# Seven block products in place of eight for the last layer of tiles two to four

## The edit

In tiles two to four the last layer is computed by seven block products in the order P1, P2, P6, P7, P4, P5, P3. Each product is 64 matmuls: four runs of 16, one run for each of the same four PSUM banks. P1, P6 and P5 begin a fresh bank; the others accumulate on what the product before left there. ScalarE copies P1 to SBUF, VectorE takes the other results out of the banks with a sum or the scale or both, and GpSimd adds them to the residual rows. The activation sums for it are made by the same twenty VectorE operations as between the two hidden layers, now also after the second one. The four sums of weight quadrants are made by sixteen VectorE operations in groups 2, 4, 6 and 8 of the first hidden layer of tile two, from weights that are loaded for it, and are stored to DRAM for tiles two to four. These tiles load 28 weight units in place of 32. The assignment of cells is mirrored in tile three, so that the first weights of the next tile find free cells. The first layer of the next tile waits for each of the four banks separately. The first tile stays as it was (last_layer_0 has the old code). Left out below: the counts of the semaphores, which follow from the new order, and the same loops with renamed helpers.

```diff
+CELL = ({"a": (0, 1), "b": (2, 3), "c": (4, 5), "d": (6, 6), "e": (7, 7)},
+        {"a": (1, 0), "b": (3, 2), "c": (5, 4), "d": (7, 7), "e": (6, 6)})
+ORD = ((0, 2, 4, 7, 3, 1, 5, 6), (1, 3, 5, 6, 2, 0, 4, 7))
+PAR = (0, 0, 1, 0)
...
+W3_T = {"B11": 1, "T3": 3, "B21": 5, "B22": 6, "T2": 7, "T1": 0, "T4": 9}
+W3_PROD = ("P1", "P2", "P6", "P7", "P4", "P5", "P3")
+W3_X = {"P1": 1, "P2": 5, "P6": 7, "P7": 3, "P4": 9, "P5": 0, "P3": 6}
+W3_FRESH = ("P1", "P6", "P5")
...
+    xs4 = [place(f"xt{i}", DM, F32, slot_at(4, 4 * KB * i)) for i in range(4)]
+    w3t = place("w3sc", DM, F32, slot_at(2, 6 * KB))
+    s1w = [place(f"s1w{i}", HALF, F32, slot_at(2, 10 * KB + 2 * KB * i)) for i in range(3)] + [s1]
+    u2w = [place(f"u2w{i}", HALF, F32, slot_at(5, 2 * KB * i)) for i in range(4)]
+    u3w = [place(f"u3w{i}", HALF, F32, slot_at(5, 8 * KB + 2 * KB * i)) for i in range(4)]
+    rbw = [place(f"rbw{i}", DM, F32, slot_at(1 if i < 4 else 7, 4 * KB * (i % 4))) for i in range(8)]
+    tmpw = (u2, u3)
+    w3q = {n: place(f"w3q{n}", 2048, BF16, slot_at(7 + i, 12 * KB)) for i, n in enumerate(("A11", "A12", "A21", "A22"))}
...
     def load_w3(e, t, j):
...
+        if t == 0:
+            src = w3_b[j % 16]
+        else:
+            name, kc = W3_PROD[j // 4], j % 4
+            src = {"P1": w3_b[kc], "P2": w3_b[4 + kc], "P4": w3_b[12 + kc], "P7": w3_s[0, kc],
+                   "P6": w3_s[1, kc], "P5": w3_s[2, kc], "P3": w3_s[3, kc]}[name]
+        e.dma_start(cell_b[c][:], src).then_inc(w_in[c], 16)
...
+        def last_layer(t):
+            G = group(t, 1, 15)
+            e.wait_ge(mm_p, n_p(G, "P5"))
+            if t < NT - 1:
+                for c in range(4):
+                    x_load(t + 1, c)
+            e.wait_ge(mm_p, n_p(G, "P4"))
+            e.dma_start(w3t[:], rowcast(rows_d[3])).then_inc(w3s_in, 16)
+            for n, name in enumerate(W3_PROD):
+                for k in range(8 * n, 8 * n + 8):
+                    part = norm_part(t, k)
+                    if part is not None and part[1] == 1 and part[0] + 4 < NB:
+                        e.wait_ge(v_norm, n_norm(t + 1, part[0], 4))
+                        x_load(t + 1, part[0] + 4)
+                for kc in range(4):
+                    if n < 5:
+                        load_w3(e, t, 4 * n + 8 + kc)
+                    elif t < NT - 1:
+                        load_l1(e, t + 1, n - 5, kc)
+                if name in ("P1", "P6"):
+                    q = ("P1", "P6").index(name)
+                    e.wait_ge(mm_w, n_w7(t, name, 3))
+                    e.wait_ge(v_tsum, n_ts2(t, 1, ("T2", "T4")[q], 15))
+                    for i in range(4):
+                        c = q * 4 + i
+                        e.wait_ge(r_st[c % 2], 16 * (t * 4 + c // 2 + 1))
+                        e.dma_start(rbw[c][:], r_d[t * NB + c]).then_inc(rw_in[c], 16)
+                if name in ("P4", "P3"):
+                    for i in range(4):
+                        c = ("P4", "P3").index(name) * 4 + i
+                        e.wait_ge(g_fin, n_gf(t, name, i))
+                        out_row(t, c, rbw[c])
...
+                    if t == 1 and lay == 0 and g in (2, 4, 6, 8):
+                        e.wait_ge(v_q, 2 * g)
+                        for i, n in enumerate(("A21", "A22", "A11", "A12")):
+                            e.dma_start(w3_s[i, g // 2 - 1], w3q[n][:]).then_inc(q_st, 16)
+                        e.wait_ge(q_st, 32 * g)
+                    if t == 1 and lay == 0 and g in (0, 2, 4, 6):
+                        if g == 0:
+                            e.wait_ge(mm_1, n_1(t, 15, "P3", 1))
+                            e.wait_ge(g_l1, n_g1(t, 15, "H12"))
+                            for i in range(4):
+                                e.wait_ge(o_st[i], 32)
+                        for i, n in enumerate(("A11", "A12", "A21", "A22")):
+                            e.dma_start(w3q[n][:], w3_b[4 * i + g // 2]).then_inc(q_in, 16)
...
+        def last_layer(t):
+            G = group(t, 1, 15)
+            for n, name in enumerate(W3_PROD):
+                x = slot_b[W3_X[name]]
+                for i in range(4):
+                    bank = ps[W3BANK[i]]
+                    if name == "P1":
+                        e.wait_ge(a_out, n_out(G, ("C11", "C11", "C21", "C12")[i]))
+                    elif name == "P2":
+                        e.wait_ge(a_w3, 4 * (t - 1) + i + 1)
+                    else:
+                        e.wait_ge(v_fin, n_fin7(t, W3_PROD[n - 1], i))
+                    if i == 0:
+                        if name == "P2":
+                            e.wait_ge(a_out, n_out(G, "C21"))
+                        if name == "P3":
+                            e.wait_ge(a_out, n_out(G, "C12"))
+                        if name in ("P6", "P7", "P4", "P5"):
+                            e.wait_ge(v_tsum, n_ts2(t, 1, {"P6": "T2", "P7": "T3", "P4": "T4", "P5": "T1"}[name], 15))
+                    for k in range(NG):
+                        c = ord_of(t)[(4 * n + k // 4) % 8]
+                        if i == 0 and k % 4 == 0:
+                            e.wait_ge(w_in[c], 16 * n_cell_w3(t, 4 * n + k // 4))
+                        m = e.matmul(bank[:], x[:, k * HALF + i * 128:k * HALF + i * 128 + 128],
+                                     cell_b[c][:, k % 4 * HALF:(k % 4 + 1) * HALF],
+                                     start=(name in W3_FRESH and k == 0), stop=(k == NG - 1),
+                                     skip_group_check=True)
+                        if k == NG - 1 or (i == 3 and k % 4 == 3):
+                            m.then_inc(mm_w, 1)
+                        if k % 8 == 7:
+                            norm_tick(t, 8 * n + 2 * i + k // 8)
...
                     product1(0, 0, ca, 0, "00", "P1", True)
+                    if t > 0:
+                        e.wait_ge(v_fin, n_bank_w3(t - 1, 0))
...
+        def w3_sum(kc, n):
+            dst, x, y, op = (("A21", "A11", "A21", OP.subtract), ("A22", "A22", "A21", OP.subtract),
+                             ("A11", "A22", "A11", OP.add), ("A12", "A12", "A22", OP.subtract))[n]
+            if n == 0:
+                e.wait_ge(q_in, 64 * (kc + 1))
+            else:
+                e.wait_ge(v_q, 4 * kc + n)
+            e.tensor_tensor(w3q[dst][:], w3q[x][:], w3q[y][:], op=op).then_inc(v_q, 1)
...
+        def last_layer(t):
+            lo, hi = slice(0, HALF), slice(HALF, DM)
+            for n, name in enumerate(W3_PROD):
+                for i in range(4):
+                    norm_tick(t, 8 * n + 2 * i)
+                    norm_tick(t, 8 * n + 2 * i + 1)
+                    if name == "P1":
+                        continue
+                    e.wait_ge(mm_w, n_w7(t, name, i))
+                    bank = ps[W3BANK[i]]
+                    if name in ("P6", "P7"):
+                        dst = (u2w if name == "P6" else u3w)[i]
+                        e.tensor_tensor(dst[:], bank[:], s1w[i][:], op=OP.add).then_inc(v_fin, 1)
+                        continue
+                    y = tmpw[i % 2]
+                    if s_gf(name, i) >= 2:
+                        e.wait_ge(g_fin, n_gf(t, name, i) - 2)
+                    if name == "P2":
+                        if i == 0:
+                            e.wait_ge(w3s_in, 16 * (t + 1))
+                            e.wait_ge(a_out, n_out(group(t, 1, 15), "C22"))
+                        e.tensor_tensor(y[:], bank[:], w3t[:, lo], op=OP.mult).then_inc(v_fin, 1)
+                        continue
+                    add = {"P4": s1w, "P5": u3w, "P3": u2w}[name][i]
+                    e.tensor_tensor(y[:], bank[:], add[:], op=OP.add).then_inc(v_fin, 1)
+                    e.wait_ge(v_fin, n_fin7(t, name, i))
+                    e.tensor_tensor(y[:], y[:], w3t[:, lo if name == "P3" else hi], op=OP.mult).then_inc(v_fin, 1)
...
+                    if (lay == 0 or t > 0) and g == 15:
+                        tsum2(t, lay, 3, 4)
...
+            if t == 0:
+                last_layer_0()
+            else:
+                tsum2(t, 1, 16, 20)
+                last_layer(t)
...
+            if t > 0:
+                for i in range(4):
+                    e.wait_ge(mm_w, n_w7(t, "P1", i))
+                    e.activation(s1w[i][:], ps[W3BANK[i]][:], AF.Copy).then_inc(a_w3, 1)
...
+        def last_layer(t):
+            for n, name in enumerate(W3_PROD):
+                for i in range(4):
+                    for k in (8 * n + 2 * i, 8 * n + 2 * i + 1):
+                        part = norm_part(t, k)
+                        if part is not None and part[1] == 0:
+                            rstd_of(t + 1, part[0])
+                    if name in ("P2", "P4", "P5", "P3"):
+                        c = i if name in ("P2", "P4") else 4 + i
+                        h = slice(0, HALF) if name in ("P2", "P3") else slice(HALF, DM)
+                        e.wait_ge(rw_in[c], 16 * t)
```

(158 more changed lines are left out.)

216 lines of the change are left out of this document (98 added, 118 removed).

## The program it belongs to

```python
xn = layernorm(x)                              # x: 16 x 2048 x 1024, f32
# branch 1: a tanh recurrence with 128 states over the sequence
#   s = tanh(s @ A.T + xn @ B.T);  y = s @ C.T + D * xn + xn;  branch1 = layernorm(y) * gamma + beta
# branch 2: ternary weights (-1, 0, 1) with a scale for each output column
h = silu((xn @ w1.T) * w1_s) * ((xn @ w2.T) * w2_s)   # 1024 -> 4096
h = gelu((h @ h1.T) * h1_s)                           # 4096 -> 4096
h = gelu((h @ h2.T) * h2_s)                           # 4096 -> 4096
out = x + branch1 + (h @ w3.T) * w3_s                 # 4096 -> 1024, the last layer
```

## Baseline

| | |
|---|---|
| time of the kernel, median of 3 runs | 4607.17 us (4550.74 to 5121.31) |
| profiled execution, its own time | 4549.94 us |
| its span, slowest core | 4548.4 us (cores 4537.8 to 4548.4) |
| granted TensorE clock by core | 0.992 to 0.996 |
| TensorE busy | 4417.1 us, 97% |
| VectorE, ScalarE, GpSimd busy | 2238.4, 845.5, 494.4 us (49%, 19%, 11%) |
| chain that ended last | TensorE 89%, VectorE 4%, issue 3%, DMA 3% |
| HBM traffic | 161 GB/s over the span |

### Profiler output for the unedited kernel

The page is one execution under the profiler, slowest core; times in us unless marked ns, Lnnn a source line. Parts: engine busy times, 40 slices in busy tenths (PEclk is TensorE's granted clock), DMA queues, the critical chain, the costliest instruction groups (busy, mean ns, idle before and its releaser), DMA issues.

```text
span 4548.4 us, 59745 instructions; the slowest of 8 cores (4537.8 to 4548.4 us)
## 1 busy us (share of the span) xinstructions
PE 4417.1 (97%) x20608; PEld 2010.7 (44%) x20608; DVE 2238.4 (49%) x3173; ACT 845.5 (19%) x1352; POOL 494.4 (11%) x558
## 2 busy tenths in 40 slices
PE   5989999999999999999999999999999999999999
PEld 2334444444444444444444444444444444444444
DVE  6963345633586334553357433554335743355431
ACT  1322211110132221111013221111102322111110
POOL 2320102200031000100013100010002300001000
PEclk9999999999999999999999999999999999999999
DMA  5788889986543223332554222332264422243225
GB/s 127 173 187 193 173 189 212 219 187 210 182 154 114 93 75 106 137 108 93 188 182 153 95 91 76 123 127 100 93 225 160 156 79 89 78 137 122 92 100 187
DMA packets 182100, 635.27 MB, mean 140 GB/s; under 512 B 20656, under 2 KB 20784, under 8 KB 181552
## 3 DMA queue, kind: packets, MB, share of 16 engines
q1 hardware_dynamic: 154512, 537.01, 34.1%
q0 software_dynamic: 27296, 94.45, 13.1%
HBM read 595.79 MB, written 138.41 MB: 161 GB/s over the span
## 4 chain that ended last, share of the span: by engine, by line
PE 89%; DVE 4%; issue 3%; DMA 3%; POOL 1%; DVEq 0%; SPq 0%; POOLq 0%
PE ps L533 66%; PE ps L552 9%; PE ps L703 8%; PE pS L552 3%; PE pC L552 2%; DVE tmp L1027 1%; DMA wcb<-h2t 1%; PE pS L514 1%; DMA h2b<-wcb 1%; DVE wch L847 0%; PE pT L491 0%; PE pC L501 0%; POOL slh L1140 0%; DMA xr<-x 0%; DMA h1b<-wch 0%
## 5 line engine op out<-in xcount | busy, mean ns | idle before, releaser
L533 PE MATMUL ps<-slh,wch 128*128 128x512 f16 x7168 | 1586.8, 381 | 16.0 <-DVE wch L957 15.6
L533 PE MATMUL ps<-slb,wcb 128*128 128x512 bf16 x7168 | 1556.4, 379 | 13.0 <-DVE wcb L957 13.0
L533 PEld LDWEIGHTS ps<-slb,wcb 128*128 128x128 bf16 x7168 | 701.6, 98 | 862.0 <-issue 19.0
L533 PEld LDWEIGHTS ps<-slh,wch 128*128 128x128 f16 x7168 | 706.1, 99 | 840.8 <-issue 30.8
L703 PE MATMUL ps<-wcb,slb 128*128 128x512 bf16 x2048 | 454.4, 382 | 10.3 <-DVE tmp L1027 10.2
L993 DVE TENSOR_TENSOR u<-ps,s 128x512 f32<-128x512 f32 x128 | 88.5, 691 | 577.8 <-PE ps L533 577.8
L552 PE MATMUL ps<-xnt,wch 128*128 128x512 f16 x1280 | 307.6, 379 | 9.2 <-DVE tmp L1027 8.3
L703 PEld LDWEIGHTS ps<-wcb,slb 128*128 128x128 bf16 x2048 | 199.4, 98 | 255.7 <-issue 26.0
L552 PE MATMUL ps<-xT,wch 128*128 128x512 f16 x1024 | 262.7, 379 | 17.2 <-DVE wch L847 14.7
L1105 ACT ACTIVATE slb<-u,spks 128x512 bf16<-128x512 f32 x128 | 92.4, 722 | 745.2 <-DVE u L1003 745.2
L1009 DVE TENSOR_TENSOR ps<-ps,s 128x512 f32<-128x512 f32 x128 | 89.4, 699 | 249.4 <-PE ps L533 245.7
(11 more groups left out here) (95 smaller groups left out, 3187.4 us busy)
## 6 DMA issues: line engine op xcount, KB each, us to landing
wch<-h1b SPq DMA_DIRECT2D x192, 512.0 KB, 3.3
wcb<-h2b SPq DMA_DIRECT2D x192, 512.0 KB, 3.5
wcb<-w3b SPq DMA_DIRECT2D x128, 512.0 KB, 4.7
wch<-w12b SPq DMA_DIRECT2D x128, 512.0 KB, 3.3
wch<-h1t POOLq DMA_DIRECT2D x64, 512.0 KB, 10.6
h1b<-wch SPq DMA_DIRECT2D x64, 512.0 KB, 8.0
wcb<-h2t POOLq DMA_DIRECT2D x64, 512.0 KB, 10.7
h2b<-wcb SPq DMA_DIRECT2D x64, 512.0 KB, 8.7
```

The lines of the kernel that those rows point to most:

```text
L533: i = e.matmul(bank[:], w[:, k * 128:(k + 1) * 128], x[:, k * HALF:(k + 1) * HALF], start=(first and k == 0), stop=(k == NG - 1), skip_gro ...
```

## On the chip

The edit saved 1.3% of the run time.

The kernel after takes 4494.34 us (median of 4, lowest 4491.89); the kernel before took 4550.72 at its lowest. The ratio is 0.9872, with a 95% interval of 0.9853 to 0.9891: 1.3% faster, some 58 us. Highest times and some medians contain disturbed executions, which the ratios leave out.

What follows compares the result with a forecast made beforehand. TensorE was taken to bound the kernel, busy 4417.1 of 4548.4 us. The sum was 4550 - 41 (matmuls) - 13 (stops) + 5 (norm steps and sums), about 4502 us, range 4480 to 4560.

Steps and rivals of the forecast that it cites:

- The matmuls: Last layer, tiles two to four: 192 matmuls leave TensorE's path, 13.6 us per 64, three times, 40.7 us saved.
- The stops at the switches: TensorE's 15 waits for scaled copies at bank switches, 10.2 us: three quarters, 7.6 us, would go.
- The handover: TensorE's 3 stops before the next tile's first layer, 8.3 us: two thirds, 5.5 us, would go.
- the norm steps and the sums: Norm steps with less room behind them, and stops from the sums: 4 to 6 us added, other new work mostly hidden.
- The tail: After the last matmul, last evacuations (4539.46) to span end (4548.4 us): about as long, with fewer VectorE operations.
- The way to the other side: Bursts of four 512 KB weight loads meet other transfers, weights 5 to 8 us late: about 4600 us; chance 0.04.

## Afterwards

### Why the prediction was right

The prediction was 4502 us for a measured 4494.34, inside its range of 4480 to 4560. **The main cause is the count: 192 of 2048 last-layer matmuls are gone.** With 64 matmuls put back in each of the three tiles, in the new order, the kernel took 4535.6 us in place of 4492 to 4494. The rest of the 58 us is stops of TensorE and falls of its clock behind them. The numbers below are those of one core, number 4, in both kernels, unless another is named.

- *The matmuls were priced at 40.7 us, from half the length of an old pass, less 0.8 us for its switch.* Right: in the last tile, without stops, 448 matmuls start over 96.4 us, 215.7 ns apart (96.4 / 447), so 192 are 41.4 us. With the 64 matmuls of each tile put back, that tile's last layer took 110.3 us, and the whole kernel some 42 us more; differences in the norm steps are part of these 42. The Trainium skill, "TensorE: Matmul & The Clock Gate", section "Back-to-back issue gap", gives 512 / 2.4 + 2.5 = 215.8 ns as the gap of an isolated matmul at the full clock; the trace shows this gap in a dense stream, and not the about 131 ns that the section gives for a stream of such matmuls.
- *The stops at the switches were put at three quarters of 10.2 us, as all four banks ended together.* The size was right: 10.2 to 2.9 us (3.4 on the slowest core), so 7.3 us where 7.6 was forecast. A bank now rests for three runs of 16 matmuls, about 10 us, before it is written again. With the seven products in the old order of banks, four in turn, stops of 0.7 to 0.9 us came back at three of six switches. Of the 7.3 us, though, 4.0 were two stops of 2.00 us that came from a norm step standing between the copies of the banks in VectorE's program. With the copies put together in the old kernel, they went too.
- *The handover was put at two thirds of 8.3 us, with no reason given.* This term was too small. The new waits stand in the first layer of the next tile, so tile one's handover changed too, and three steps fell from 3.1 or 3.2 us to 0.2 or 0.3, 8.7 us in all. With only these waits changed in the old kernel it took 4542.5 us, against 4550.7 and more before.
- *The clock was left out of the sum.* This step was missing. In the old order one stop of 2.00 us stood in the middle of tile two, and the 16 matmuls behind it took 5.30 us, 1.7 us more than the 3.62 us that 16 take at full clock. Tile three had the same (a stop of 2.00 us, then 5.26 us for 16). With VectorE's copies put together in the old kernel, the stop and the fall of the clock both went, and its last layers took 123 us in place of 126.3. What a fall costs in the end is less: on two other cores the same stop of 2.00 us in tile two was followed by none, TensorE then waited 0.44 us for the next copy, and the layer took 125.3 us.
- *4 to 6 us were to come back from the norm steps and the sums.* The direction was right and the size too large: 2.9 us came back, all from the norm steps. Tile two's last layer waited 1.27 us for its second norm step where it had waited 0.45 for its third, tile three's 1.74 us where it had not waited, and the rest is two waits that grew by 0.2 us each. This term moves from core to core: the first of these waits was between 0.68 and 2.53 us over the eight cores. The sums cost nothing that can be seen: TensorE's waits in the hidden layers of tile two were 2.1 and 1.2 us both before and after.
- *The tail was to stay about as long.* Right: 6.8 us before and 6.9 after.
- *The way to the other side was late weights, by bursts of four loads.* It did not happen: the landing of a weight unit has a median of 4.5 us where it had 4.7, and no wait of TensorE for them shows. What came late were residual rows: GpSimd waited for them in tiles two and three, with the norm steps behind it. In the busiest stretch, the first 27 us of the last layer of tile two, the DMA share was 0.91, against 0.93 before.

The sum with the measured terms is 41.4 + 7.3 + 8.7 + 3.3 for the clock in two tiles, less 2.9 for the norm steps: 57.8 us. The forecast total of 49 us was short mainly because it left out 3.3 us for the clock and 3.2 of the handover, and charged 2.1 too much. On the same core the last layers and handovers together became 60.4 us shorter. Of the missing 2.6 us some 1.8 are the eleven stops themselves, each of which costs about 0.16 us more than its idle time: in the last tile, three stops of 0.16 us idle made the layer 111.3 us long, and without them, with the copies first, it took 110.3. That the sum also lies near the 58 us of the slowest core is in part luck, as cores differ by some 10 us in tile one alone.

The order of the runs on the banks matters too: the seven products with four banks in turn took 4509 us at the least, 17 more than with long runs.

### What to carry to other kernels

When blocks of matmuls share a few PSUM banks, let each bank be finished in one long run, so that it ends well before it is needed again, and let each consumer wait for its own bank. Where the order of banks has to stay, take the results out of all banks before anything else that the same engine has to do. Such edits are worth testing alone, before any saving of arithmetic: here, of 4550 us, the waits for each bank were 9 us, and the copies first about 18 (4531.2 against 4549.1 us, lowest times), for a few edited lines. The two overlap, since the copies first already shortened the handover by 1.8 us at each of three places, and they were not tried together. A wait belongs in the sum with the clock behind it, and a wait that guards a hand-over has to be counted at every place that runs the new code.

### What the runs showed that was not expected

A stop of the same length is followed by a fall of the clock in one place and not in another. In one execution of the kernel before, the same stop of 2.00 us in the middle of tile two was followed by a fall on six cores and by none on two. In the kernel after, a wait of 2.27 us in tile two's last layer was followed by a fall on one core, and a wait of 2.53 us at the same place on another core by none. It is the same between the two kernels. At the start of tile two's hidden layers core 0 stands 2.08 us in both kernels. Before (timeline, then the stretch with the clock in the column before the last two):

```profile
1408.21 3.62 PE L533 MATMUL ps<-slh,wch 128*128 128x512 f16 x16
1413.90 6.38 PE L533 MATMUL ps<-slh,wch 128*128 128x512 f16 x21 [2.08 <-DVE wch L957]
...
1416.00:1420.00 4.00, 4.00 (x15) 1.52 (x14) 1.13 (x3) 0.00 (x0) 0.00 (x0) 0.70 0.01 4
```

After:

```profile
1407.15 6.20 PE L658 MATMUL ps<-slh,wch 128*128 128x512 f16 x28 [2.08 <-DVE wch L1197]
...
1409.00:1413.00 4.00, 4.00 (x21) 1.79 (x19) 2.58 (x3) 0.00 (x0) 0.00 (x0) 1.00 0.00 0
```

21 matmuls took 6.38 us in the first and 28 took 6.20 in the second, and these hidden layers differ by 1.7 us over the whole (790.0 and 788.3). A difference of 1.7 us between two kernels is thus no sign of their code. The Trainium skill, "TensorE: Matmul & The Clock Gate", section "What's actually happening", says that the window in which the chip watches TensorE's activity runs freely and is not reset when a kernel starts; that fits two outcomes behind one stop, though no run here tests it.

A residual addition on GpSimd that waits for its rows also holds the norm step that stands behind it in GpSimd's program. In tile two of the kernel after (core 4) the addition at 2223.76 had waited 14.67 us for its transfer, GpSimd's part of the norm step began at 2224.99, VectorE waited 3.72 us for that part, and TensorE waited 1.27 us for VectorE. The rows of that transfer had been asked for at 2214.75. Tile three had the same (GpSimd waited 14.13 us for its rows, TensorE 1.74 us), and so had the kernel with the matmuls put back (16.61 and 4.17 us in tile two). So most of what the norm steps cost hangs on when the residual rows land.
